# A fused attention and expert block on one core: each recomputed score half placed in front of its full-width score chunk

### What does this kernel compute?

```python
logits = jnp.einsum('bnc,bmc->bnm', pre, pre) / jnp.sqrt(jnp.float32(c))
score = jnp.einsum('bhnd,bhmd->bhnm', q, k) / jnp.sqrt(jnp.float32(dh))
final_logits = pi[0] * logits[:, None, :, :] + score
attn = jax.nn.softmax(final_logits, axis=-1)
out = jnp.einsum('bhnm,bhmd->bhnd', attn, v)
```

### What was edited?

With values at hand (all but the first four heads), TensorE's order in a head is before: chunk 0, half 0, chunk 1, half 1, tiled chunk 2, values, tiled chunk 3, values. After: half 0, chunk 0, half 1, chunk 1, and the rest as before. Without values it is before: chunk 0, half 0, chunk 1, chunk 2, half 1, chunk 3. After: half 0, chunk 0, chunk 1, chunk 2, half 1, chunk 3. No instruction is added or removed, and every wait stays with its instruction.

```diff
                     values = not (first and g == 0)
-                    if more and (st == 0 or not values):
-                        pe_score_chunk(pe, ahead, ah, 2 * st)
+                    if more and st and not values:
+                        pe_score_chunk(pe, ahead, ah, 2)
                     if step % 16 == 0:
                         pe.wait_ge(c_loaded[h // 8], (t + 1) * 64)
                         pe.wait_ge(qd_loaded[h // 8], (t + 1) * S2_READY)
...
                     mm.then_inc(s2_done, 1)
                     if more and st == 0:
+                        pe_score_chunk(pe, ahead, ah, 0)
+                        if not values:
+                            pe_score_chunk(pe, ahead, ah, 1)
+                    elif more and values:
                         pe_score_chunk(pe, ahead, ah, 1)
-                    elif more and not values:
+                    elif more:
                         pe_score_chunk(pe, ahead, ah, 3)
```

### What did one profiled run look like?

The page is one execution under the profiler, slowest core; times in us unless marked ns, Lnnn a source line. Parts: engine busy times, 40 slices in busy tenths (PEclk is TensorE's granted clock), DMA queues, the critical chain, the costliest instruction groups (busy, mean ns, idle before and its releaser), DMA issues.

```text
span 612.3 us, 13142 instructions
## 1 busy us (share of the span) xinstructions
PE 560.0 (91%) x5169; PEld 300.9 (49%) x5169; DVE 428.1 (70%) x1286; ACT 368.6 (60%) x455; POOL 150.0 (24%) x195
## 2 busy tenths in 40 slices
PE   5898999999999999999999999899999976869893
PEld 4343544555455455545555554455455434348641
DVE  7699777898789789878967787897973048213224
ACT  3674867666766766766776767666768814224321
POOL 6720098900000220000004310060010042700072
PEclk9999999999999999999999999999999988979997
DMA  4455023124431550105101010002210240124313
GB/s 107 136 118 125 1 83 111 42 35 66 57 60 36 82 166 2 40 14 147 54 2 41 2 40 14 28 3 39 71 28 3 59 149 9 52 77 121 87 47 90
DMA packets 46180, 37.45 MB, mean 61 GB/s; under 512 B 4904, under 2 KB 42024, under 8 KB 45928
## 3 DMA queue, kind: packets, MB, share of 16 engines
q1 hardware_dynamic: 34680, 21.57, 14.1%
q0 software_dynamic: 2768, 9.61, 6.8%
q10 hardware_dynamic: 8672, 5.45, 3.0%
HBM read 23.90 MB, written 12.06 MB: 59 GB/s over the span
## 4 chain that ended last, share of the span: by engine, by line
PE 75%; DVE 10%; issue 4%; POOL 4%; ACT 4%; DMA 2%; SPq 0%; ACTq 0%; DVEq 0%; POOLq 0%
PE psum L773 15%; PE psum L505 15%; PE psum L424 10%; PE psum L414 10%; PE psum L381 5%; DVE junk L434 5%; PE psum L1128 3%; POOL sorted_tokens L1031 2%; PE psum L391 2%; ACT work L849 2%; PE psum L1607 2%; PE psum L1045 2%; PE psum L519 2%; PE psum L1047 2%; PE psum L1145 1%
## 5 line engine op out<-in xcount | busy, mean ns | idle before, releaser
L434 DVE CUSTOM_DVE_ANT_0 junk<-psum,logits 128x512 bf16<-128x512 f32 x512 | 340.0, 690 | 72.3 <-PE psum L414 37.0
L849 ACT ACTIVATE work<-psum 128x1024 f32<-128x1024 f32 x256 | 251.5, 1021 | 89.2 <-PE psum L773 87.7
L773 PE MATMUL psum<-qd,kd 128*128 128x256 bf16 x1024 | 155.5, 273 | 2.2 <-ACT work L849 1.2
L505 PE MATMUL psum<-work,v_aug 128*9 128x256 f32 x2048 | 151.9, 379 | 0.7 <-ACT av_sb L838 0.7
L773 PEld LDWEIGHTS psum<-qd,kd 128*128 128x128 bf16 x1024 | 98.2, 98 | 53.8 <-issue 15.1
L414 PE MATMUL psum<-kd,qz 128*128 128x512 bf16 x286 | 109.1, 383 | 3.2 <-DVE row_max L434 2.4
L424 PE MATMUL psum<-kd,qz 128*32 128x512 bf16 x904 | 89.2, 384 | 6.5 <-DVE row_max L434 6.5
L505 PEld LDWEIGHTS psum<-work,v_aug 128*9 128x9 f32 x2048 | 51.9, 90 | 42.3 <-issue 2.3
L414 PEld LDWEIGHTS psum<-kd,qz 128*128 128x128 bf16 x286 | 27.8, 97 | 50.6 <-DVE row_max L434 39.0
L424 PEld LDWEIGHTS psum<-kd,qz 128*32 128x32 bf16 x904 | 23.7, 94 | 48.3 <-DVE row_max L434 27.4
L434 DVE DVE_READ_ACCUMULATOR2_ANT row_max<- 128x1 f32 x512 | 42.4, 83 | 0.0
(11 more groups left out here) (248 smaller groups left out, 543.6 us busy)
## 6 DMA issues: line engine op xcount, KB each, us to landing
qd<-q_parts SPq DMA_DIRECT2D x24, 96.0 KB
sorted_tokens<-zero_rows POOLq DMA_DIRECT2D x8, 256.0 KB, 4.9
kd<-L_ffn_gate_up_proj SPq DMA_DIRECT2D x1, 2048.0 KB, 9.9
kd<-sorted_tokens SPq DMA_DIRECT2D x8, 256.0 KB, 2.8
expert_outputs<-preT ACTq DMA_DIRECT2D x8, 256.0 KB, 2.3
k_parts<-work SPq DMA_DIRECT2D x6, 256.0 KB, 3.5
qd<-q_parts SPq DMA_DIRECT2D x24, 64.0 KB
k_parts<-kd POOLq DMA_DIRECT2D x6, 256.0 KB, 2.6
```

Of the source, the lines that this page charges most:

```text
L434: dve.tensor_tensor_reduce(out=junk[:, c % 2, :], in0=psum[:, S1B + c % 2, :], in1=logits[:, t % 2, nt, half * CH:(half + 1) * CH], scale= ...
L505: mm = pe.matmul(avp[32 * j:32 * j + DH + 1, g % 2, :], v_aug[:, vb, m, g * GH + j, :], probs[:, g % 2, j, m, :], start=(m == 0), stop=(m ...
L773: mm = pe.matmul(s2p[:, m, :], kd[:, b, h, keys], qd[:, h, :], start=False, stop=True, skip_group_check=True)
L849: act.activation(probs[:, g % 2, h % GH, 4 * st:4 * st + 4, :], s2p[:, 4 * st:4 * st + 4, :], ACT.Exp).then_inc(exp_done, 1)
```

### How fast was the old version?

| | before |
|---|---|
| median of 3 runs | 612.93 us (612.8 to 613.42) |
| the profiled execution | 614.34 us, span 612.3 us |
| TensorE busy | 560.0 us (91%) |
| VectorE busy | 428.1 us (70%) |
| ScalarE busy | 368.6 us (60%) |
| chain that ended last: TensorE, VectorE | 75%, 10% |
| TensorE matmuls idle before L414, L424, ending with VectorE's row maximum for the most part | 3.2 us, 6.5 us |
| ScalarE idle before the exponentials (L849) | 89.2 us |
| mean granted TensorE clock | 0.983 of full speed |

### What happened to the run time?

The kernel now needs 3.9% more time.

The changed kernel took 638.12 us (median of four runs, 636.04 to 640.64) against 613.17 us before: the ratio is 1.0392, with a 95% interval of 1.0347 to 1.0438. It is slower by 25 us. The two of its four runs with a mean granted TensorE clock of 0.981 and 0.983 of full speed took 636.36 and 636.04 us, those with 0.978 and 0.975 took 640.64 and 639.87 us.

What follows compares the result with a forecast made beforehand. The prediction took TensorE to bound the heads, with a new wait on VectorE. 117 heads at 0.16 to 0.2 us gave 19 to 23 us, taken as 18 us: 631 us, range 620 to 642.

Steps and rivals of the forecast that it cites:

- The price of a head: In a quiet head, TensorE newly waits about 0.3 us and the head grows by 0.16 us, to 3.01 us.
- the terms taken off the sum: First heads, heads with inserted logits matmuls and heads without values: adjustments named before taking 18 us from 19 to 23 us.
- The length of the new chain: From chunk 0 through VectorE to the first tiled chunk: 0.42 plus 0.74 us, 1.16 us.
- The price per head and the sum: Over 117 heads, 0.16 to 0.2 us each gives 19 to 23 us; 18 us was taken.
- First heads of a block: Heads whose halves carry transposes were to hide the new wait; no separate size given.
- The four heads without values: They were to lose more, since chunks 0 and 1 then stand side by side; no size given.
- Heads with inserted logits matmuls: In these heads the wait was to move to the second tiled chunk; no size given.
- The way to the other side: Idle before score matmuls (9.7 us) vanishes and the new wait hides in inserted work: about 604 us; faster given 0.05.

Runs made afterwards that it cites:

- the kernel before with the write: Against the kernel before: VectorE also writes a small unread buffer (128 x 128 float32) ahead of every chunk 0's reduction; 618.24 us beside 613.96, ratio 1.006.

### Why was the prediction right?

The prediction gave 631 us with a range of 620 to 642 and called for a slower kernel; 638.12 us was measured, against 613.17 before. The main cause of the 25 us is the one it named: the matmul of the first tiled chunk may not start until VectorE has reduced chunk 0, which takes 1.17 us from chunk 0's start, and with the halves in front of their chunks TensorE has only 0.86 us of work between the two. It waits 0.3 to 0.4 us there in most heads, and 0.2 to 0.3 us of that is added to the head; the other 0.1 us stood there before too, where 1.30 us of work took 1.41. The price of a head and the terms taken off the sum were mis-sized, as told below; 1.2 us of the 25 belong to a lower granted clock in the first head of the profiled run.

- **The length of the new chain.** Forecast: 1.16 us from chunk 0 to the tiled chunk, and a quiet head (one without inserted work) of 3.01 us in place of 2.85. Measured in the trace after: 1.17 us and 3.03 us. But the head of 2.85 us was not a usual one: VectorE came to its chunk 0 0.70 us after the start, the tiled chunk followed 1.44 us after it, and the heads beside it have 0.43 us, 1.41 us and a length of 2.82 us. So the loss of a quiet head is 0.21 us, and not the 0.16 forecast. The 1.16 us was put together from two rows of the trace before: how soon VectorE begins a chunk it stood idle for (0.42 us), and how soon after a reduction's start a waiting chunk is let go (0.74 us). The first of them agrees with the Trainium skill, TensorE: Matmul & The Clock Gate, section Single matmul latency, whose form for the warm clock gives an estimate of (398 + 512) / 2.4 = 379 ns for one matmul of 512 columns; the rows here show VectorE's start 0.42 us after the matmul's. The row of the matmul itself has 0.38 us, but its end is modelled.
- **That it is this wait and nothing else in the order.** Forecast, and shown: with each product with the values also moved in front of its tiled chunk, both halves still in front, the distance was 1.40 us again, the quiet head 2.83 us, and the kernel took 617.89 us (ratio to before 1.0058). With only the second half moved the kernel took 635.65 us, and the same 1.17 us stood between chunk 1 and the second tiled chunk. With 0.08 us more on VectorE's way, six blocks of the changed kernel grew by 5.3 us and those of the kernel before by 1.7.
- **Why TensorE can't do something else meanwhile.** The products with the values stand behind the waiting chunk and don't depend on it; in the trace they begin 0.22 us after it. The Trainium skill says in PSUM — Partial Sum Buffer, section Engine vs sequencer instructions, that matmuls start and complete in program order; the traces agree, as moving these products in front of the chunk took the wait away.
- **The price per head and the sum.** Forecast: 0.16 to 0.2 us in 117 heads, 19 to 23 us, and then 18 us after taking something off. Measured: 0.207 us on average in the 96 heads of six blocks, and 24.5 us over all heads, of which 1.2 us are the lower clock in the first. Besides the quiet head of 2.85 us, two terms were mis-sized. The distance of 1.16 us holds for 47 heads; in 39 it is 1.26 to 1.32 us, and the 22 of them that are heads 4, 8 and 12 of a block lose 0.29 to 0.30 us. And what was taken off wasn't there. First heads of a block were to hide the wait; they don't (the interval that ends in a first head went from 4.24 to 4.47 us, the one that begins there from 3.57 to 3.75): it moves to the second tiled chunk, which starts 1.17 us after chunk 1. The four heads without values were to lose more; three of their intervals stayed at 4.01, 3.81 and 3.81 us, the same as before.
- **Heads with inserted logits matmuls.** Forecast: the wait moves to the second tiled chunk. Shown: there it is, 1.17 us after chunk 1, and those three intervals lose 0.25, 0.40 and 0.21 us. With only the first half moved, both chunks stood ahead of the inserted matmul; the loss of two of them shrank by 0.36 and 0.17 us. A further 0.22 and 0.18 us a block were saved in the first and the fifteenth head, which have transposes at that place. The kernel took 630.06 us.
- **The way to the other side.** The idle time before score matmuls was to vanish, for 604 us. It didn't: before the tiled chunks it rose from 6.5 to 18.0 us on TensorE's matmuls, and from 48.3 to 98.1 us on their weight loads. Before the full-width chunks it did fall on the weight loads, from 50.6 to 19.0 us, but on the matmuls only from 3.2 to 2.9, and the time didn't follow it. ScalarE gained nothing: its idle time before the exponentials went from 89.2 to 94.4 us.

### What carries over to other kernels?

With two buffers between two engines, write down for every pair of uses of one buffer the producer's work that lies between them, and compare it with the time of the way there and back (here 1.17 us); a pair that falls short makes the producer wait, however idle both engines look on average. Here 0.86 us of work stood against 1.17, and a quiet head lost 0.21 us. Take the head from which such a sum is read from several alike, as one can be off (2.85 us, where its neighbours had 2.82). A uniform alternation of chunks and other work held 1.40 us at every pair of a quiet head, and so did its mirror image; two buffered pieces side by side did not. When a wait can't be avoided, put the independent work in front of the waiting instruction, not behind it.

### What did the runs show that was not expected?

- A write of 128 x 128 float32 on VectorE lasts 0.17 us in its row, but it put off the next reduction by 0.08 us only: the rows overlap (248.86 to 249.03, and 248.94). The reductions do the same, starting 0.61 us after one another with rows of 0.69 us. The Trainium skill, VectorE: DVE Perf Modes, section The DRAIN you can't avoid, says that the next operation does not start until the pipeline has emptied, and adds that one that is not held starts earlier. The starts shown in these rows lie before the end of the row ahead, so for a sum the distance between starts has to be used, and not the length of a row.
- One conversion of VectorE (L452) took 4.01 us in the profiled run of the kernel before with the write, where the same conversion has a median of 0.204 us and a longest of 1.00 us in the profile of the kernel before. It held up everything behind it once, in the first block, TensorE for 4.17 us. No run was made to find out why.
- TensorE's granted clock fell to the lower level in the first head of two of the three traces with that head in the new order, and the half with its transposes took 2.56 us in place of 1.34. In the changed kernel TensorE had been busy for 1.16 of the 2.00 us from 57 to 59 us, ahead of the fall; in the kernel before it was 1.24 of the same 2.00, and there the clock stayed up. What brings the fall on is open. One such stretch costs a profiled run 1.2 us, about as much as the change costs in six quiet heads.
